# Cross-attention and mixture-of-experts block: another order of the 18 expert steps, with the second half's shared step last

### What does this kernel compute?

```python
x = x + tanh(g_xattn[0]) * attention(layernorm(x), ctx_1024, Wq, Wk, Wv)
y = layernorm(x)
weights, idx = gate(y, w_gate)          # grouped top-k: 2 of 4 groups, 4 of 16 experts
combine = (one_hot(idx, 16) * weights[..., None]).sum(1)
g = silu(einsum('th,efh->tef', y, w1_e))
u = einsum('th,efh->tef', y, w3_e)
routed = einsum('tef,ehf,te->th', g * u, w2_e, combine)
shared = (silu(y @ w1_s.T) * (y @ w3_s.T)) @ w2_s.T
out = x + tanh(g_ffn[0]) * (routed + shared)
```

### Which lines change?

The order of the steps becomes a list: the first half as before, then the second half's eight routed steps, then its shared step. The second half's turn of the weights is placed after the down part of step 5 and ahead of the up part of step 9; it was after that up part. ScalarE's copy of the turned weights comes after the silu of step 8; it was after that of step 9. The parts of the router stand where they stood, and so does the finish of the first half (both conditions give step 12).

```diff
--- before.py
+++ after.py
@@ -58,7 +58,14 @@
 HTILES = TILES // HALVES
 FT = EXPERTS * HIDDEN // P + 1
 WCOLS = FT * P
-STEPS = HALVES * FT
+ROUTED = FT - 1
+SHARED = FT - 1
+SHARED1_AT = 17
+STEP_ORDER = [(0, SHARED)] + [(0, t) for t in range(ROUTED)] + [(1, t) for t in range(ROUTED)]
+STEP_ORDER.insert(SHARED1_AT, (1, SHARED))
+STEPS = len(STEP_ORDER)
+FIRST_STEP = [min(i for i, (k, _) in enumerate(STEP_ORDER) if k == h) for h in range(HALVES)]
+LAST_STEP = [max(i for i, (k, _) in enumerate(STEP_ORDER) if k == h) for h in range(HALVES)]
 END_STEPS = 2
 PIECES = 2
 PT_RING = 3
@@ -69,7 +76,9 @@
 
 TURN_Y3 = 4
 LOGITS3 = TURN_Y3 + 1
-TURN_COMB1 = LOGITS3 + 4
+TURN_COMB1 = 8
+MOVE_COMB1 = 8
+ROUTER1_AT = {5: (0, 1), 6: (2, 3)}
 WARM = (8, 2, 1)
 
 ALU = mybir.AluOpType
@@ -165,7 +174,6 @@
         done_keys = cN[:, 0:BATCHES - 1, :].rearrange("p a b -> p (a b)")
         done_scores = cT_lo[:, :, :].rearrange("p a b -> p (a b)").bitcast(F32)
         done_hi = cT_hi[:, :, :].rearrange("p a b -> p (a b)").bitcast(F32)
-        ROUTED = FT - 1
         COPIES = P // EXPERTS
         weight = [done_keys[:, k * BANK:(k + 1) * BANK] for k in range(ROUTED)] \
             + [done_scores[:, k * BANK:(k + 1) * BANK] for k in range(ROUTED // 2)] \
@@ -299,15 +307,15 @@
 
 
         def is_shared(i):
-            return i % FT == 0
+            return STEP_ORDER[i][1] == SHARED
 
         def w_tile(i):
-            t = FT - 1 if is_shared(i) else i % FT - 1
+            t = STEP_ORDER[i][1]
             return slice(t * P, (t + 1) * P)
 
         def routed_steps(i):
 
-            return i + 1 - (i // FT + 1)
+            return sum(not is_shared(k) for k in range(i + 1))
 
         def gate_done(eng, i):
 
@@ -585,7 +593,7 @@
                 if i == TURN_Y3:
                     move_y(3)
                 silu_of(i)
-                if i == TURN_COMB1:
+                if i == MOVE_COMB1:
                     move_comb(1)
                 if i == LOGITS3:
 
@@ -828,7 +836,7 @@
             def finish(h):
 
                 w = HTOK // PIECES
-                dve.wait_ge(s_down, STEPS - 1 + PIECES if h == HALVES - 1 else FT * (h + 1))
+                dve.wait_ge(s_down, STEPS - 1 + PIECES if h == HALVES - 1 else LAST_STEP[h] + 1)
                 for n in range(PIECES):
                     a = h * HTOK + n * w
                     nc.vector.scalar_tensor_tensor(out=out_sb[:, a:a + w], in0=acc[h][:, n * w:(n + 1) * w],
@@ -895,13 +903,10 @@
                 combine(i)
                 if i == TURN_Y3 - 1:
                     yT_low(3)
-                if i == LOGITS3:
-                    router(1, 0)
-                    router(1, 1)
-                if i == LOGITS3 + 1:
-                    router(1, 2)
-                    router(1, 3)
-                if i == FT + LAG:
+                if i in ROUTER1_AT:
+                    for part in ROUTER1_AT[i]:
+                        router(1, part)
+                if i == LAST_STEP[0] + LAG + 1:
                     finish(0)
             finish(1)
 
@@ -1027,7 +1032,7 @@
                 ins.then_inc(s_combT, 1)
 
             def up(i):
-                h = i // FT
+                h = STEP_ORDER[i][0]
                 tok = slice(h * HTOK, (h + 1) * HTOK)
                 if i == 0:
                     pe.wait_ge(s_exp, NCH * TILES)
@@ -1047,14 +1052,14 @@
                                     yT_hi[:, tok], yT_lo[:, tok])).then_inc(s_h3, 1)
 
             def down(i):
-                h = i // FT
+                h = STEP_ORDER[i][0]
                 if i == 0:
                     pe.wait_ge(s_whi, 3)
                     pe.wait_ge(s_wlo, 3)
                     pe.wait_ge(s_oT, BATCHES)
-                if i == FT:
+                if i == FIRST_STEP[1]:
                     pe.wait_ge(s_combT_sb, HALVES)
-                first, last = i % FT == 0, i % FT == FT - 1
+                first, last = i == FIRST_STEP[h], i == LAST_STEP[h]
                 if i >= STEPS - END_STEPS:
                     for n, m in enumerate(pieces(i)):
                         pe.wait_ge(s_z, i + n + 1)
@@ -1135,11 +1140,11 @@
                     up(i)
                 if i == LOGITS3:
                     logits(3)
-                if i == TURN_COMB1:
-                    turn_comb(1)
                 if i == TURN_Y3:
                     turn_y(3)
                 down(i - LAG)
+                if i == TURN_COMB1:
+                    turn_comb(1)
 
 
 # ---- launch: one core; the host only lays the arrays out ----
```

### What does the profiler show before the change?

One profiled execution on the slowest core, in us unless ns is written; L12 is line 12 of the kernel. 1 busy time (PEld: TensorE's weight loads), 2 busy tenths in 40 slices (PEclk: granted clock), 3 DMA queues, 4 the chain that ended last, 5 costly groups with the idle time before them and its releaser, 6 DMA issues.

```text
span 118.3 us, 1889 instructions
## 1 busy us (share of the span) xinstructions
PE 107.7 (91%) x568; PEld 91.6 (77%) x568; DVE 90.0 (76%) x255; ACT 65.8 (56%) x144; POOL 49.9 (42%) x42
## 2 busy tenths in 40 slices
PE   5879989999999999999999998997999379999990
PEld 5769977979989889798989887875886348888850
DVE  1578978827849939795699998589999974999742
ACT  4165999577197192746665432349973083746500
POOL 2240821292706606220170203059661368796910
PEclk9999999999999999999999999999999999999999
DMA  3997699970060000000000000399700008995002
GB/s 87 319 387 264 244 419 423 416 286 27 0 202 6 0 0 0 0 0 0 0 6 0 0 3 0 88 203 249 174 1 0 0 0 190 211 242 159 3 3 89
DMA packets 6370, 13.89 MB, mean 117 GB/s; under 512 B 1108, under 2 KB 2776, under 8 KB 6360
## 3 DMA queue, kind: packets, MB, share of 16 engines
q1 hardware_dynamic: 6072, 13.65, 37.4%
q10 hardware_dynamic: 288, 0.13, 0.4%
HBM read 9.06 MB, written 0.52 MB: 81 GB/s over the span
## 4 chain that ended last, share of the span: by engine, by line
PE 51%; DVE 16%; POOL 10%; issue 9%; DMA 6%; ACT 5%; SPq 1%; DVEq 0%; POOLq 0%
PE ps_x L984 11%; POOL z_lo L436 9%; PE ps_x L968 7%; PE ps_s L914 6%; PE ps_s L916 5%; PE ps_s L915 5%; DMA x_sb<-in_x 3%; ACT probs L472 3%; DMA cN<-combT 3%; DVE attn_scale L683 2%; PE ps_x L1069 2%; PE ps_x L916 2%; PE ps_x L915 2%; DVE chunk_max L657 2%; PE ps_x L914 2%
## 5 line engine op out<-in xcount | busy, mean ns | idle before, releaser
L984 PE MATMUL ps_x<-pT,cN 128*128 128x256 f32 (+1 forms) x104 | 26.9, 381 | 0.2
L436 POOL TENSOR_TENSOR z_lo<-probs,z_hi 128x512 fp32r<-128x512 f32 x11 | 17.1, 1559 | 13.4 <-ACT z_hi L535 13.4
L984 PEld LDWEIGHTS ps_x<-pT,cN 128*128 128x128 f32 (+1 forms) x104 | 17.7, 190 | 2.0 <-issue 0.7
L657 DVE TENSOR_REDUCE chunk_max<-ps_s 128x1 f32<-128x800 f32 (+2 forms) x21 | 14.3, 706 | 3.0 <-PE ps_s L916 3.0
L968 PE MATMUL ps_x<-ident,probs 128*128 128x128 f32 (+1 forms) x104 | 16.0, 274 | 0.5 <-ACT probs L472 0.5
L472 ACT ACTIVATE probs<-ps_s,neg_max 128x800 f32<-128x800 f32 (+2 forms) x21 | 14.6, 709 | 2.5 <-DVE neg_max L663 2.4
L395 POOL TENSOR_TENSOR rstd<-vareps,neghalf 128x2 f32<-128x2 f32 (+1 forms) x7 | 5.9, 847 | 23.6 <-DVE vareps L625 23.5
L484 ACT COPY pT<-ps_x 128x512 f32<-128x512 f32 x16 | 9.4, 586 | 11.6 <-PE ps_x L968 11.4
L968 PEld LDWEIGHTS ps_x<-ident,probs 128*128 128x128 f32 (+1 forms) x104 | 12.7, 140 | 3.0 <-ACT probs L472 0.8
L405 POOL TENSOR_TENSOR cT_lo<-cT,cT_hi 128x800 fp32r<-128x800 f32 (+2 forms) x9 | 10.5, 1194 | 10.6 <-ACT cT_hi L452 10.6
L410 POOL TENSOR_TENSOR w_lo<-w_raw,w_hi 128x1152 fp32r<-128x1152 f32 x3 | 7.9, 2641 | 13.4 <-DVE w_hi L652 13.4
(11 more groups left out here) (131 smaller groups left out, 233.7 us busy)
## 6 DMA issues: line engine op xcount, KB each, us to landing
cN<-in_ctxN SPq DMA_DIRECT2D x4, 768.0 KB
cT<-in_ctxT SPq DMA_DIRECT2D x3, 800.5 KB, 10.5
cN<-combT SPq DMA_DIRECT2D x8, 256.0 KB, 4.9
cT_lo<-combT SPq DMA_DIRECT2D x4, 256.0 KB, 4.2
cT_hi<-combT SPq DMA_DIRECT2D x4, 256.0 KB, 5.0
w_raw<-in_w1T SPq DMA_DIRECT2D x1, 576.0 KB, 10.3
w_raw<-in_w3T SPq DMA_DIRECT2D x1, 576.0 KB, 11.2
w_raw<-in_w2T SPq DMA_DIRECT2D x1, 576.0 KB, 3.7
```

Of the source, the lines that this page charges most:

```text
L436: nc.gpsimd.tensor_tensor(z_lo[:, k, :], z[i % Z_RING], z_hi[:, k, :].bitcast(F32), ALU.subtract).then_inc(s_zlo, 1)
L657: nc.vector.tensor_reduce(chunk_max[:, s, c:c + 1], chunk_scores(s, c), AX.XY, ALU.max).then_inc(s_cmax, 1)
L984: ins = nc.tensor.matmul(ps_o[:, 0:SEQ], cN[0:r, b, t * D:(t + 1) * D], pT[0:r, g % PT_RING, n * SEQ:(n + 1) * SEQ], start=(t == 0), stop= ...
```

### What were the times without the change?

| what | before |
|---|---|
| time, median of 3 (lowest to highest) | 121.02 us (120.67 to 121.44) |
| profiled execution: time, span | 121.11 us, 118.3 us |
| busy in the span | TensorE 107.7, VectorE 90.0, ScalarE 65.8, GpSimd 49.9 us |
| granted TensorE clock, whole span | 1.00 |
| pitch of the 128x512 matmuls of a step, in the chain of waits | 0.23 us |
| TensorE busy, 90 to 98 us | 5.26 of 8.00 us |
| TensorE busy, 98 to 113.2 us | 15.20 of 15.20 us |

### Did it help?

New time over old: 1.0087, so slower.

| what | before | after |
|---|---|---|
| time, median (lowest to highest), 20 executions each | 120.89 us (119.70 to 122.73) | 122.50 us (120.94 to 123.56) |
| ratio after to before, 95% interval | | 1.0087 (1.0057 to 1.0117) |
| profiled execution: time, span | 121.11 us, 118.3 us | 123.23 us, 120.4 us |
| granted TensorE clock, mean of the profiled span | 1.00 | 0.986 |

The change made the kernel slower by 0.9%, some 1.05 us. The ratio leaves out executions over 1.5% above the fastest of their kernel; of the changed kernel these are seven, all with a lowered clock, so it rather understates the loss: the medians of all 20 are 1.6 us apart.

The account below looks back on a forecast made before the run. TensorE was taken to bound the kernel except in one hole around the second half's turn; 0.3 us lost there by step 11, no holes after and almost nothing won at the end gave 121.3 us, range 120.5 to 122.2 us.

Parts of the forecast that it names:

- the class (within 1%): Whole kernel: time within 1% of before, chance 0.82; faster by over 1% 0.06, slower by over 1% 0.12.
- The longer wait: TensorE ahead of the second half's turn: waits some 1.4 us more, as six matmuls now follow the wait.
- The step that failed: TensorE behind the turn: from 94.01 us, 18 matmuls take 4.19 us, so up 11 starts at 98.2 us, 0.3 us lost.
- the sum: TensorE from turn to step 11: longer wait, less the 0.77 us wait for z_lo of step 7, loses 0.3 us.
- the named ways to a slower kernel: Step 9's broadcast some 2 us late: new TensorE hole of 1 to 2 us, about 122.7 us.
- The order of the steps: TensorE from up 11 on: the same matmuls as before, without holes.
- The broadcast weights: Step 9: weights land near 98.3 us, z_lo ends near 101.3 us, TensorE asks near 102 us; little slack, but enough.
- The tail: Kernel's end: shared step saves VectorE its combine, but the last six float32 matmuls run without a wait; almost nothing won.

### Why was the prediction right in class and range but missed the main cause?

- **Main cause.** The change makes TensorE wait 3.35 us, where it waited 1.97 us, for the second half's routing weights (`comb`), which it then turns (transposes). Behind that wait TensorE ran at half its clock for nearly 3 us, and this is most of the loss. The change was forecast at 0.3 us slower, within 1%; it measured 0.9% slower (ratio 1.0087, 1.0057 to 1.0117), about 1.05 us. With the wait partly filled by matmuls whose result is thrown away, so that 1.15 us of it were left, the changed kernel took 120.55 us beside 120.70 us for the kernel before (ratio 0.9990, 0.9967 to 1.0013), and its clock stayed at 0.997 to 1.00.
- **Right in part by luck.** The direction and the class (within 1%) were right, but the loss is over three times the forecast one. By the ratio the changed kernel stands at about 121.9 us, near the upper end of the range of 120.5 to 122.2 us, and the plain median of its 20 executions, 122.50 us, is above it. The range was wide enough to hold a cost that nobody had put into it.
- **The longer wait: right.** VectorE's comb does not depend on the up part of step 9, so putting that part behind the turn lengthens the wait by six matmuls. 1.97 us became 3.35 us, where 1.4 us more was forecast.
- **The step that failed.** It was said that 18 matmuls from the turn on take 4.19 us, at the 0.23 us that they take at full clock, and that step 11 so starts 4.6 us after the turn. It started 5.91 us after it. The turn took 1.12 us for 0.66 us, and the first matmuls came at 0.43 us. With the wait partly filled and the clock at 1.00 the distance was 4.66 us. So in the traces the loss without the clock is 0.34 us, as forecast, and the clock's part is 1.25 us in an execution where it falls. (The times do not resolve the 0.34 us: filled alike, the two kernels are 0.07 us apart, with overlapping intervals.) The clock fell, to a mean of 0.972 to 0.986 over the span, in 14 of the 20 executions of the changed kernel, whose median is 122.9 us; the six at 0.998 to 1.00 have a median of 121.2 us. That this is so near the forecast of 121.3 us is in part chance, as the kernel before, against which it was reckoned, ran at a mix of clocks.
- **The clock had no term in the sum.** Nor was it among the named ways to a slower kernel. The profile before showed 1.00 throughout, but that was one execution. Of 29 more executions of the kernel before, 15 had a clock of 0.982 to 0.991. These took only about 0.5 us more (120.94 against 120.47 us). No trace of the kernel before with a fallen clock was kept; what shows why it costs less there is the new order with the turn put back behind the up part of step 9. There the clock fell as well, and part of the slow stretch ran in time in which TensorE would have waited for GpSimd's z_lo of step 7, the low part of that step's result: the turn and step 11 were 4.84 us apart, only 0.52 us more than at full clock. The early turn removed this cushion of 0.77 us and put more work straight behind the hole, so the fall is paid in full. An estimate from these numbers: 0.34 us always, 1.25 us in 14 of 20 executions, less the 0.5 us in about half of those of the kernel before, makes about 1.0 us.
- **The order of the steps: all but free, as forecast.** With the old order of steps and the early turn alone, the kernel had the same wait (3.36 us) and, within 0.01 us, the same way to step 11 (5.92 us), and was slower than the kernel before (ratio 1.0183, 1.0083 to 1.0283, from two executions and with a delay of its own far ahead of the turn). With the new order and the old turn, filled, the kernel took 120.78 us beside 120.48 us for the old order, filled. That difference is of the size of 0.37 us more between step 11 and the tail in the trace, part of it a late z_lo of step 9; the intervals of the two overlap.
- **The broadcast weights: right in the outcome, with less room than forecast.** Step 9 needs them one step earlier and the early copy brings them earlier. VectorE waited 1.02 us for them and TensorE not at all; the risk that was named as the way to a clearly slower kernel did not come about. But some 0.7 us of room were forecast between the end of GpSimd's z_lo of step 9 and TensorE's need of it. At full clock, with the wait filled, z_lo of step 9 ends at 102.27 us (100.41 + 1.86) and TensorE takes it at 102.52 us: 0.25 us.
- **The tail: right.** The shared step at the end saves VectorE one multiplication, but TensorE runs without a wait from step 11 to its last matmul in both kernels (15.31 and 15.34 us to the float32 matmuls), so nothing is won there.
- **Left open.** Whether the longer wait also makes the fall more frequent: 14 of 20 against 15 of 29 does not settle it. Nor is it settled why the executions of the changed kernel with a fallen clock lie 1.7 us above the others when the trace shows 1.25 us. Slow matmuls in the first 13 us, which one profile of another kernel shows, are a candidate that was not tested.

### What carries over to other kernels?

Work that stands in front of a wait is worth more than its own duration when it is moved behind it: the wait grows by that work, and if the granted clock falls in it, the moved work then runs at half speed. Before moving matmuls past a wait, look at the granted clock of several executions, not of one, and at the next wait behind: slack there hides a fallen clock, and a change that removes the slack exposes it. Matmuls into a bank that is overwritten anyway are a cheap test of whether the clock is the cause. Fill enough of the wait, and take enough executions: with 2.03 us left the clock stayed up in four of four here, but behind a wait of 1.98 us it fell in four of four, and only the runs with about 1.1 us left and 12 executions each told the clock apart from the order of steps.

### What did the runs show of the hardware?

- After a wait of only 1.98 us on TensorE the granted clock fell as well, in all four executions of the kernel with the new order and the turn put back behind the up part of step 9 (means of 0.982 to 0.986). In the profiled one it did so after TensorE had taken up work again. Its stretches, with length, busy time and instructions of TensorE, its weight loads, VectorE, ScalarE and GpSimd, then the granted clock, DMA share, GB/s:

```profile
91.80:93.80 2.00, 0.03 (x2) 0.01 (x1) 1.93 (x12) 0.22 (x1) 1.07 (x1) 1.00 0.00 0
93.80:94.50 0.70, 0.70 (x5) 0.70 (x6) 0.57 (x2) 0.00 (x0) 0.00 (x0) 0.83 0.00 0
94.50:97.40 2.90, 2.90 (x9) 2.23 (x8) 2.55 (x4) 2.48 (x5) 1.50 (x1) 0.50 0.34 75
```

- In the kernel before, with the same wait of 2.0 us, it fell in about half of the executions (15 of 29). With about 1.1 us of the wait left it was below 0.99 in one of 36. With 2.03 us left, behind twelve filler instructions, it stayed at 1.00 in four of four. So the length of the wait alone does not tell whether it falls.
- The same kernel thus has two medians by the clock, 120.5 and 120.9 us before and 121.2 and 122.9 us after the change, and the executions around them overlap before the change. A median of three executions is a draw from that mixture.
- In one execution (the early turn in the old order) the matmuls of 400 columns between 10 and 13 us started 0.33 us apart, against 0.18 us in another kernel's profile, while the granted clock of that stretch read 1.00. Read the pitch beside the clock:

```profile
10.00:13.30 3.30, 3.30 (x12) 3.10 (x11) 1.59 (x3) 0.41 (x2) 0.00 (x0) 1.00 0.77 228
```
